# Last attention of a four-layer network: two tiles' scores summed on TensorE, limits applied elsewhere, and another order of VectorE's steps

### Which function is being tuned?

```
x = x + ...                                   # three earlier layers, each an attention and a second branch
xn = _layernorm(x, axis=-1)                   # "n3" in the kernel
x = x + _L3_attn_ref(xn, ...) + _L3_ffn_ref(xn, ...)

# inside _L3_attn_ref: DM = 128, H = 16, D = 4
h = _layernorm(x, ln1_g, ln1_b)               # "n4"
q = (h @ Wq.T).reshape(b, n, H, D, 2).transpose(0, 1, 4, 2, 3).reshape(b, n, 2 * H, D) * scale
k = (h @ Wk.T).reshape(b, n, H, D, 2).transpose(0, 1, 4, 2, 3).reshape(b, n, 2 * H, D)
v = (h @ Wv.T).reshape(b, n, H, 2 * D).transpose(0, 2, 1, 3)
att = jnp.einsum('bnqd,bnkd->bnqk', q, k)     # for each token 32 x 32 scores, summed over 4 channels
att = jnp.nan_to_num(att)                     # the limits of the scores
att = jax.nn.softmax(att.astype(jnp.float32), axis=-1)
lam = jnp.exp(jnp.sum(lq1 * lk1)) - jnp.exp(jnp.sum(lq2 * lk2)) + LAMBDA_INIT
att6 = att.reshape(b, n, 2, H, 2, H)
att2 = att6[:, :, 0, :, 0, :] - lam * att6[:, :, 1, :, 1, :]
out = jnp.einsum('bnah,bhnd->bnad', att2, v)
out = _rmsnorm(out) * (1.0 - LAMBDA_INIT)
out = out.reshape(b, n, d)
src2 = out @ Wo.T + bo                        # then a residual, a norm and a relu MLP
```

### What does the change do?

For the third and fourth tile (k = 2 and 3) VectorE no longer adds the channels' products. It writes the first product to a free part of SBUF instead of PSUM, and TensorE adds the three parts with six products by the identity (`sum_products`, queued behind `p_a3_w` of tile k - 2), into the two PSUM banks from which the maximum is taken. GpSimd's products of the next tile wait for that sum. For all tiles the clamp of the 1024 scores is gone: the 32 row maxima are clamped, the lower limit goes into the subtraction as a maximum, and the upper limit into ScalarE, which takes max(-x, 0) (`Relu` with scale -1) and then the exponential of its negative: two passes instead of one. VectorE's order is written out: the third tile's products come before `mixture(1)`, its distances after `x_center`, the fourth tile's distances after `mixture(2)`, and `x_scale` behind them.

```diff
--- before.py
+++ after.py
@@ -308,6 +308,11 @@
         half_by_head = lambda i: by_head[:, :, i * G * D:(i + 1) * G * D].rearrange("p h (a d) -> p h a d", a=G)
         F1_BANKS, F1_SLOTS = (4, 5, 7, 2), (4, 5, 6, 8)
 
+        SUMMED_ON_PE = (2, 3)
+        first_product = lambda k: scratch(2 * (k % 2), 2)
+        exps = lambda k: (6, 4)[k % 2]
+        two_of = lambda at: B[:, at:at + 2, :].rearrange("p a t -> p (a t)")
+
         block = ctx.enter_context(nc.Block())
 
 
@@ -904,6 +909,17 @@
                 wait_for(te, "a_f3_b")
                 did(dense3(512 + 2048, lambda k: B[:, 12 + k, :], 4, 1, (0,)), "p_f3_y")
                 x_turned("next")
+
+                def sum_products(k):
+
+                    wait_for(te, f"v_a3_d{k - 1}", f"v_a3_p{k}0")
+                    for src, ready in ((first_product(k), None), (two_of(8), f"g_a3_{k}"), (two_of(exps(k)), f"v_a3_p{k}1")):
+                        if ready:
+                            wait_for(te, ready)
+                        for half in range(2):
+                            ins = mm(ps[4 + half][:], W("ident"), src[:, half * T:half * T + T], ready is None, ready == f"v_a3_p{k}1")
+                    did(ins, f"p_a3_s{k}")
+
                 for k in range(NT - 1):
                     wait_for(te, f"v_a3_w{k}", f"g_a3_w{k}")
                     for h in range(H):
@@ -913,6 +929,8 @@
                         x_mean("next")
                     elif k == 1:
                         x_var("next")
+                    if k + 2 in SUMMED_ON_PE:
+                        sum_products(k + 2)
                 idle(7, 8)
                 l0_products("next")
                 r1_var("next")
@@ -1393,28 +1411,31 @@
                 s3 = sb("s3", [P, 32])
                 shares = ps[3][:, 0:32]
                 second_part = ps[3][:, 32:32 + H * H]
-                exps = lambda k: (6, 4)[k % 2]
-
-                def weights(k):
-
-                    def product(d, dst):
+
+                def products(k):
+                    own()
+                    for d, dst in enumerate((first_product(k) if k in SUMMED_ON_PE else scores, two(exps(k)))):
                         did(tt(square(dst), q3[:, k, d].unsqueeze(2).to_broadcast([P, 32, 32]),
-                               k3_[:, k, d].unsqueeze(1).to_broadcast([P, 32, 32]), ALU.mult))
+                               k3_[:, k, d].unsqueeze(1).to_broadcast([P, 32, 32]), ALU.mult), f"v_a3_p{k}{d}")
+
+                def distances_to_max(k):
+
                     e = exps(k)
-                    own()
-                    product(0, scores)
-                    product(1, two(e))
-                    own()
-                    did(tt(scores, scores, two(e), ALU.add))
-                    wait_for(v, f"g_a3_{k}")
-                    own()
-                    did(tt(scores, scores, two(8), ALU.add), f"v_a3_s{k}")
-                    own()
-                    did(v.tensor_scalar(scores, scores, FLT_MAX, -FLT_MAX, ALU.min, ALU.max))
+                    if k in SUMMED_ON_PE:
+                        wait_for(v, f"p_a3_s{k}")
+                    else:
+                        own()
+                        did(tt(scores, scores, two(e), ALU.add))
+                        wait_for(v, f"g_a3_{k}")
+                        own()
+                        did(tt(scores, scores, two(8), ALU.add), f"v_a3_s{k}")
                     own()
                     did(v.tensor_reduce(s3[:, :], square(scores), AX.X, ALU.max))
                     own()
-                    did(tt(sq(e), square(scores), s3[:, :].unsqueeze(2).to_broadcast([P, 32, 32]), ALU.subtract), f"v_a3_d{k}")
+                    did(v.tensor_scalar(s3[:, :], s3[:, :], FLT_MAX, -FLT_MAX, ALU.min, ALU.max))
+                    own()
+                    did(v.scalar_tensor_tensor(sq(e), square(scores), -FLT_MAX, s3[:, :].unsqueeze(2).to_broadcast([P, 32, 32]),
+                                               ALU.max, ALU.subtract), f"v_a3_d{k}")
 
                 def mixture(k):
 
@@ -1454,13 +1475,21 @@
                            pair[:, 0, 0:G * H].rearrange("p (a h) -> p h a", a=G).unsqueeze(3).to_broadcast([P, H, G, D]),
                            v3[:, k].rearrange("p d h -> p h d").unsqueeze(2).to_broadcast([P, H, G, D]), ALU.mult), f"v_a3_w{k}")
 
-                weights(0)
-                for k in range(NT):
-                    if k + 1 < NT:
-                        weights(k + 1)
-                    mixture(k)
-                    if k < NT - 1:
-                        (x_copy, x_center, x_scale)[k]("next")
+                products(0)
+                distances_to_max(0)
+                products(1)
+                distances_to_max(1)
+                mixture(0)
+                x_copy("next")
+                products(2)
+                mixture(1)
+                x_center("next")
+                distances_to_max(2)
+                products(3)
+                mixture(2)
+                distances_to_max(3)
+                x_scale("next")
+                mixture(3)
                 own()
                 wait_for(v, "a_a3_oo")
                 did(v.tensor_reduce(B[:, 6, 0:NT * H], B[:, 8, :].rearrange("p (q d) -> p q d", d=D), AX.X, ALU.add), "v_a3_ss")
@@ -1756,8 +1785,10 @@
 
                 def weights(k):
                     wait_for(sc, f"v_a3_d{k}")
-                    e = (6, 4)[k % 2]
-                    did(fn(B[:, e:e + 2, :], B[:, e:e + 2, :], ACT.Exp), f"a_a3_e{k}")
+                    e = B[:, exps(k):exps(k) + 2, :]
+                    did(fn(e, e, ACT.Relu, scale=-1.0))
+                    own()
+                    did(fn(e, e, ACT.Exp, scale=-1.0), f"a_a3_e{k}")
 
                 for k in range(4):
                     if k == 0:
@@ -1775,7 +1806,7 @@
                         x_square("next")
                 x_rstd("next")
                 r1_square("next")
-                wait_for(sc, f"p_a3_w{NT - 2}", f"v_a3_s{NT - 1}")
+                wait_for(sc, f"p_a3_w{NT - 2}", f"p_a3_s{NT - 1}")
                 own()
                 did(fn(B[:, 8, 0:(NT - 1) * P], ps[1][:, 0:(NT - 1) * P], ACT.Square))
                 wait_for(sc, f"v_a3_w{NT - 1}")
@@ -1924,7 +1955,7 @@
 
                 def products(k):
                     if k:
-                        wait_for(g, f"v_a3_s{k - 1}")
+                        wait_for(g, f"p_a3_s{k - 1}" if k - 1 in SUMMED_ON_PE else f"v_a3_s{k - 1}")
                     for d in (2, 3):
                         did(tt(two(4 + 2 * d).rearrange("p (r s) -> p r s", r=32),
                                q3[:, k, d].unsqueeze(2).to_broadcast([P, 32, 32]), k3_[:, k, d].unsqueeze(1).to_broadcast([P, 32, 32]), ALU.mult))
```

### Where does the old version spend its time?

How to read it: one execution, slowest core, us unless ns; L and a number is a source line. 1 busy time by engine, 2 the same in 40 slices (tenths; PEclk the granted TensorE clock), 3 DMA queues, 4 the chain that set the end, 5 groups by cost and what they waited for, 6 DMA issues and landing times. The chain is left out here.

```text
span 9567.5 us, 126140 instructions
## 1 busy us (share of the span) xinstructions
PE 7222.8 (75%) x50004; PEld 3223.8 (34%) x50004; DVE 5641.6 (59%) x7138; ACT 4109.8 (43%) x7525; POOL 2018.0 (21%) x2182
## 2 busy tenths in 40 slices
PE   5778777787777877778777777777777777777777
PEld 2333333333333333333333333233332333333333
DVE  4574665746657465573755747557375573755647
ACT  3434444344443444444444444454344543445434
POOL 1131211302113031130311303112031120312203
PEclk9888887888888888788897888888888888888888
DMA  2110011000111001110010100101101011010110
GB/s 57 15 25 10 16 18 23 17 10 16 18 23 17 9 16 22 20 17 9 16 25 17 17 12 13 25 17 18 15 11 24 17 18 15 12 22 17 18 14 18
DMA packets 154615, 172.31 MB, mean 18 GB/s; under 512 B 27992, under 2 KB 151064, under 8 KB 151416
## 3 DMA queue, kind: packets, MB, share of 16 engines
q1 hardware_dynamic: 153976, 163.55, 9.5%
HBM read 47.42 MB, written 4.19 MB: 5 GB/s over the span
## 5 line engine op out<-in xcount | busy, mean ns | idle before, releaser
L1537 ACT ACTIVATE B<-psum 128x512 f32<-128x512 f32 (+3 forms) x4096 | 1873.1, 519 | 1992.8 <-PE psum L549 730.7
L993 DVE TENSOR_REDUCE neg_maxes<-psum 128x2 f32<-128x1024 f32 (+3 forms) x2048 | 1996.2, 1021 | 991.0 <-PE psum L504 400.1
L454 PE MATMUL psum<-B,wall 128*128 128x512 f32 (+2 forms) x4072 | 1664.8, 555 | 843.3 <-POOL B L1946 322.6
L454 PEld LDWEIGHTS psum<-B,wall 128*128 128x128 f32 (+1 forms) x4072 | 737.1, 231 | 1495.5 <-issue 548.5
L566 PE MATMUL psum<-B,V 128*18 128x512 f32 (+3 forms) x8192 | 1019.7, 573 | 22.7 <-ACT B L1537 22.7
L1906 POOL TENSOR_TENSOR B<-B 128x512 f32<-128x512 f32 x512 | 644.7, 1267 | 974.9 <-DVE B L1314 974.9
L1860 POOL CAST peak_parts<-peakT 16x128 bf16<-16x128 f32 x256 | 71.5, 279 | 3513.4 <-DVE peakT L1004 3513.4
L539 PE MATMUL psum<-Q,K 51*128 51x512 bf16 (+3 forms) x2048 | 533.0, 331 | 94.1 <-ACT B L1537 61.2
L454 PE MATMUL psum<-B,Q 128*128 128x512 f32 x1024 | 547.2, 661 | 43.5 <-DVE wT L1360 43.5
L501 PE MATMUL psum<-K,Q 48*128 48x128 bf16 (+3 forms) x2048 | 433.4, 340 | 179.5 <-DVE neg_maxes L993 88.0
L498 PE MATMUL psum<-K,Q 57*128 57x512 bf16 x1024 | 285.6, 516 | 264.5 <-issue 132.0
(11 more groups left out here) (338 smaller groups left out, 12457.5 us busy)
## 6 DMA issues: line engine op xcount, KB each, us to landing
Q<-qp SPq DMA_DIRECT2D x588, 64.0 KB
K<-kp SPq DMA_DIRECT2D x588, 64.0 KB
Q<-in_w SPq DMA_DIRECT2D x16, 2048.0 KB, 8.5
Q<-B SPq DMA_DIRECT2D x192, 64.0 KB
Q<-peak_parts SPq DMA_DIRECT2D x768, 4.0 KB
K<-B SPq DMA_DIRECT2D x96, 64.0 KB
K<-pair SPq DMA_DIRECT2D x96, 64.0 KB
N<-in_x SPq DMA_DIRECT2D x17, 256.0 KB, 4.5
```

Of the source, the lines that this page charges most:

```text
L454: return te.matmul(dst, lhsT, rhs, start=first, stop=last)
L993: v.tensor_reduce(neg_maxes[:, :].rearrange("p (g f x) -> p g f x", g=GROUPS, f=2)[:, g, :, k], ring(n)[:, :, 0:w], AX.X, ALU.max, negate= ...
L1537: fn(prob[:, u % 2, j, lo:T], second_bank(m)[:, lo:T], ACT.Exp).then_inc(exped, 1)
```

### How fast was the old version?

| what | value |
|---|---|
| time, median of three runs | 9563.55 us |
| the profiled execution: its own time, its span | 9569.32 us, 9567.5 us |
| busy, share of the span: TensorE matmul | 7222.8 us, 75% |
| VectorE | 5641.6 us, 59% |
| ScalarE | 4109.8 us, 43% |
| GpSimd | 2018.0 us, 21% |
| second batch, 1189 to 1238 us (49 us): VectorE busy | 46.81 us |
| the same stretch: TensorE matmul, ScalarE, GpSimd busy | 26.47, 9.08, 26.50 us |
| the same stretch: granted TensorE clock | 0.81 of full speed |
| there, ScalarE's two passes of the reciprocal root in `x_rstd` | 0.69 and 0.63 us |
| there, ScalarE's exponential of one tile; `x_center` on VectorE | 1.06 us; 0.69 us |

### What happened to the run time?

New time over old: 1.0233, so slower.

The changed kernel takes 9787.84 us (median of four runs, 9758.06 to 9807.73) beside 9562.94 us for the kernel before: 1.0233 times as long, with a 95% interval from 1.0205 to 1.026. The direction was forecast, the size was not: +225 us instead of +150.

The account below looks back on a forecast made before the run. The prediction took VectorE to bound the stretch: 20 us of new waits against 10.6 us saved, about 9.3 us later per batch, times 16 batches +150 us, giving 9,713 us, range 9,660 to 9,775.

Parts of the forecast that it names:

- VectorE bounds the stretch, and the change takes 10.6 us off it: Second batch, 1189.2 to 1237.6 us: VectorE almost gapless; smaller clamps, dropped additions and a shorter `x_scale` save some 10.6 us per batch.
- The waits are worth 20 us: Same stretch: VectorE's new waits, for TensorE's sums, in the mixtures and before `x_scale`, cost 20 us against 10.6 saved.
- 9.3 us per batch, nothing behind it absorbs that, 150 us: `mixture(3)` starts about 9.3 us later, nothing behind it absorbs that; times 16 batches, +150 us.
- Faster by 10.6 us per batch if the waits hide (9,394 us): Other side: sums and GpSimd's passes land inside VectorE's remaining work, 10.6 us saved whole, 9,394 us; faster by over 0.2%: 5%.

### Why was the prediction wrong?

**The main cause: one chain through three in-order queues.** Of the 225 us more, 180 lie in the last attention, and there the changed kernel is slower because a chain takes over from VectorE: TensorE adds up the heads of the first tile, then sums the third tile's scores; GpSimd's products of the fourth tile wait for that sum; GpSimd's weighted pass of the second tile stands behind those products though its input and its buffer were ready 12.3 us earlier (1236.6 against 1248.95 us); and TensorE's heads of the second tile wait for it, with the fourth tile's sum behind them. The run that only put that weighted pass ahead of the fourth tile's products shortened the last attention from 66.87 to 59.92 us per batch, 6.95 of the 11.23 us that the change had added, and the kernel to 9650.39 us. With the reciprocal root also taken ahead of the last exponential it was 57.57 us and 9607.95 us, 1.0023 times the kernel before. The remaining 1.93 us over the 55.64 of before still contain waits for the two sums, 3.93 and 3.87 us.

**VectorE bounds the stretch, and the change takes 10.6 us off it: nearly right.** It was 9.26 us. One term of the sum was mis-sized, the clamp: I put the 32-wide one at 0.3 us. It took 0.73 us in three of four tiles, and 0.18 in the fourth, so each of the first three tiles saved 0.4 us less than I took. `x_scale` did fall from 2.09 to 0.69 us.

**The waits are worth 20 us: right in sum.** (Those that the prediction names add up to 19.6 us; less the 10.6 saved that is 9.0 us per batch, and it took 9.3.) They were 20.93: 2.18 us for the heads of the first tile (forecast 1), 3.93 for the third tile's sum (4), 6.45 in `mixture(2)` (6), 4.72 for the fourth tile's sum (5), 3.65 for rectifier, exponential and root (3.6). The second mis-sized term goes with TensorE's clock. I took 5.4 us for adding up a tile's heads from before; it took 6.70 and 6.01 us, 1.9 us more together. Only 0.9 us show as longer waits, as VectorE's own work was larger than forecast too, and what it does while a sum is outstanding shortens its wait. The granted clock was 0.50 of full speed, the lower of its two levels (1.2 and 2.4 GHz), over the first 3.2 us of the slower addition, and 0.59 in the mean over the next 3.5; in the sixth batch, where the clock was 1.00 at that place, the first tile's heads took 3.81 us, and the last attention of that batch was 63.6 instead of 67.3 us. Ahead of the slow addition TensorE had stood idle for 5.45 us, ahead of the fast one for 3.75; but behind 3.77 us of idle time the same addition took 6.35 us in the third batch, so the idle time alone does not decide it. The Trainium skill, "TensorE: Matmul & The Clock Gate", section "What's actually happening", says that the throttled clock (1.2 GHz) is what the array falls back to, and that activity releases it to 2.4 GHz. The trace agrees: 0.50 behind the idle stretch, 1.00 in the sums that followed.

**9.3 us per batch, nothing behind it absorbs that, 150 us: here the sum failed.** `mixture(3)` started 11.67 us later in the second batch, and the whole last attention took 11.23 us more in the mean, 180 us per launch: the clamps and the additions over the heads had been taken too short. That is 30 us of the 75 us missed. The other 45 lie outside the last attention, which I had put at nothing, and my range had no room for them. A second series of the unedited changed kernel gave 9785.73 us beside 9591.77 us, by the medians 194 us more (interval 176 to 222), of which its own last attention makes 178. The kernel before gave 9562 to 9564 us in one series and 9557 to 9609 us in later ones, and its median moved by 29 us while that of the changed kernel moved by 2, so most of the 45 us is where the reference happened to stand. Even ahead of the first changed instruction the two profiled executions are 8 us apart, at a granted clock of 1.00 against 0.53 in the 20 us before, and a second profile of the changed kernel stood at 1.00 there and within 1 us of the kernel before. The runs don't settle whether a small part of the 45 belongs to the change.

**Faster by 10.6 us per batch if the waits hide (9,394 us): it did not happen.** With the sums back on VectorE in the new order the attention took 64.15 us, with the sums on TensorE in the old order 69.12 us; only the new limits paid alone, 53.09 us instead of 55.64. Neither the order nor the place of the sum is the whole loss, and they lose in different places. In the new order GpSimd's second weighted pass waits behind the fourth tile's products, with or without sums on TensorE. In the old order it waited 0.32 us, and VectorE stood still for 10.11 and 10.44 us in front of the two sums, each of which comes behind the heads of the tile two before it. Both together cost 66.87 us. Even with GpSimd's pass and the root moved forward, 57.57 us, the sums on TensorE and the new order cost 4.48 us more than the limits alone. GpSimd's pass moved forward with the sums on VectorE was not run.

### What carries over to other kernels?

Taking work off the busiest engine pays only if its new suppliers are done in time, so follow every in-order queue to the next buffer's release, not only the engine that is relieved. Look there for a step whose input is ready and whose buffer is free but which stands behind a step that waits: exchanging the two gave back 6.95 of 11.23 us here and adds no instruction. And before a difference of half a percent is explained, see by how much the same kernel moves between series: 2 us in one, 49 us in another.

### What did the runs show of the hardware?

A VectorE step on a few columns can cost four times its length when GpSimd works: the clamp of 128 x 32 in SBUF took 0.73 us where a GpSimd product was under way and 0.18 us where GpSimd was idle. In the changed kernel the one at 1213.43 us ended at 1214.16, and the first of the two GpSimd products that began at 1212.22 (3.78 us for both, so 1.89 each) ended at 1214.11. In the same way, in the kernel before, `x_scale` took 2.09 us from 1235.39 us on beside the weighted pass of 1234.30 to 1236.94 us; in the changed kernel, without one, 0.69 us.

```profile
1234.30 2.64 POOL L1946 TENSOR_TENSOR B<-pair,B 128x1024 f32<-128x1024 f32 x1 [11.43 <-DVE pair L1440]
```

Not every step was slowed: 1024-wide steps with an operand in PSUM kept their 1.22 to 1.23 us, and so did a row sum with its operand in SBUF, 1.22 us at 1223.80 us beside GpSimd's products and 1.22 us at 1270.94 us without. The Trainium skill, "SBUF — State Buffer", section "SBUF: two separate sides", says that VectorE and GpSimd share one pair of ports, that a VectorE instruction in a two-port mode or with two inputs in SBUF needs it, and that whichever engine starts first holds it for a whole instruction while the other blocks. The trace agrees: the clamp ends 0.05 us behind the GpSimd instruction that it met, and `x_scale`, with two inputs in SBUF, 0.54 us behind.

ScalarE's additional pass over 1024 columns took 1.06 us and cost nothing as long as the exponential was wanted later: with the limits alone the last attention was 2.55 us shorter. In the changed kernel it lay ahead of `x_scale`, inside a wait of 3.65 us.
